# Two gated networks ended by halves, a channel scale multiplied into weights in an earlier stage, and two transposes moved in one queue

## The chip, the cores and the metric

The kernel is one program on all eight cores of one Trainium2 chip. Each core computes two of the sixteen sequences (512 rows of 256 channels) and reads all weights itself; the cores exchange nothing. The metric is the device time of one execution in microseconds, that of the slowest core.

## The reference, cut to what matters

```python
x = L0_attn_x                                                     # 16 sequences x 256 rows x 256 channels, fp32
x = _layernorm(x + _L0_attn_ref(x, Wqkv, Wproj))                  # causal softmax attention, 16 heads of 16
x = _layernorm(x + _L0_ffn_ref(x, gate_w, up_w, down_w, gate_s, up_s, down_s))
x = _layernorm(x + _L1_attn_ref(x, ...))                          # gated delta rule: 16 key heads, 32 value heads of 128
x = _layernorm(x + _L1_ffn_ref(x, packed 4-bit weights, scales))  # 2048 inner channels

def _L0_ffn_ref(...):                                             # 704 inner channels, weights -1, 0 or 1
    g = einsum('th,ih->ti', x, gate_w) * gate_s
    u = einsum('th,ih->ti', x, up_w) * up_s
    return einsum('ti,hi->th', silu(g) * u, down_w) * down_s      # down_s: one factor per output channel
```

## The kernel before

Five engines run queues written out by hand and meet through semaphores: TensorE (PE), VectorE (DVE), ScalarE (ACT), GpSimd (POOL) and SyncE (SP), which issues all DMAs. Each stage is a block of its own, and the next block starts when every engine is through. `X` holds the 512 rows as four tiles of 128 rows by 256 channels. `XT` is the same, turned (channels on partitions). `XH` and `XL` are its high and low parts: a product in float32 is made as three matmuls of rounded operands (high x high, high x low, low x high). ACT makes a high part by a copy that rounds, DVE or POOL the low part by a subtraction (L567, L568, L695, L103).

The stages, in order, with the functions that the change touches:

1. `softmax_attention` (blocks of two tiles, b = 0 and 1). 16 units of two heads each. `steps` (L151 on) lists the order for every engine. In `weigh(j)` TensorE crosses keys and queries, ACT takes the exponential, POOL masks the result by an `affine_select` (L223) and TensorE sums two units at a time when both are masked (L316; the sums of units 14 and 15 are issued in `weigh(17)`). After unit 13 comes `out_project(0)`: on POOL that is the power of the norm of the first two tiles (L74). Three copies that unpack the last network's weights ride on POOL behind units 1, 3 and 5. SP issues the loads of later stages (list `later`, semaphore `s_later`), the scale `ds` last.
2. `gated_ffn` "f0". For each of six slices of inner channels: six matmuls for the gate, six for up (L636), and, two slices later, twelve for down (L614), which add up in PSUM banks 4 to 7, one per row tile. The end: DVE scales the down sums by channel (L720) and adds them to X (L723), two tiles at a time, then `Norm` handles four tiles together: statistics (L59), mean and variance (L66), the sum with epsilon (L69), the power -0.5 on POOL (L74), rows (L81), transposes on TensorE into two banks (L90), copies on ACT to XT and XH (L97), the low part on DVE (L103).
3. `linear_attention`. Sixteen heads in a software pipeline, then `drain` for the last ones. For the last head the work is split into halves t = 0 and 1 (even and odd row tiles): DVE scales y (L1480), TensorE turns it (L1762), DVE gates it (L1487), ACT and DVE split it into high and low (L1240, L1491), TensorE multiplies by the output weights (twelve matmuls for each half, L1736), DVE adds to X (L1496). Then the norm, in two halves as well. DVE's order is fixed: scale half 1, low part of half 0, `next_low(0)`, gate half 1, add half 0, statistics of half 0, low part of half 1, and so on.
4. `gated_ffn` "f1", the same code with sixteen slices and four-bit weights; POOL multiplies them by their scales. Its end adds with one fused instruction for two tiles (L725), has no transposes, and SP stores X in two transfers, each behind two of the rows (L600).

In the profile digits are left out of names: `f_banks` belongs to f0 or f1 according to the time. "sa" is the softmax stage, "delta" the linear one. L520 and L902 are where waits at the blocks' bounds are recorded.

## Time and profile before

| | |
|---|---|
| three runs, us | 785.80, 777.73, 781.43 (median 781.43) |
| profiled execution, its own time | 786.79 |
| its span (slowest core, core 1) | 785.1 |
| spans of cores 0 to 7 | 768.9, 785.1, 778.6, 771.2, 773.0, 773.7, 771.2, 770.0 |
| granted clock, cores 0 to 7 | 0.941, 0.925, 0.924, 0.939, 0.934, 0.934, 0.941, 0.941 |
| busy on core 1: PE, PEld, DVE, ACT, POOL | 699.4, 599.3, 587.6, 437.4, 371.9 |

```profile
## 2 busy tenths in 40 slices
PE   5999595588999999999999999999999988849996
PEld 4666384467888888888888888888888877737885
DVE  2654245877898989989899898998989874465554
ACT  1323352455666766766667666676765665424441
POOL 2322242543274564745747456474564543325540
PEclk9956797878999999999999999999999999968998
DMA  8700001112112031020210203203021014800000
```

The page's second part cuts the span into 40 slices of 19.6 us; a digit is the busy share of an engine in tenths, PEclk the clock granted to TensorE in tenths of its full rate. On core 1 the softmax stage fills the first 91 us, f0 ends at 131, linear attention at 707, f1 at 785. TensorE is busy nearly all the time in the long middle; at the seams between the stages its share falls.

### The profile page before, as it was taken

Reading aid. Unit: us, or ns where it says so; the run is one execution under the profiler, and the core shown is the slowest. Engines: PE = TensorE matmul, PEld = TensorE weight load, DVE = VectorE, ACT = ScalarE, POOL = GpSimd, SP = SyncE. Lnnn points to the kernel's source line nnn. Section 1 sums busy time; section 2 is a strip of 40 time slices with the busy share of each in tenths; the row PEclk is TensorE's granted clock in tenths of the full one; section 3 lists DMA queues with packets and bytes.
Section 4 is the critical chain, followed back from the end, with each engine's and each line's share of the span. In section 5 each row is a group of like instructions: output and inputs, shape, how many; then the busy total and the mean of one; then the engine's idle time right before and its main releaser. Section 6 shows DMA issues by size and latency. Waiting matters only on the chain. (4 is left out here: it accounts for less than half of the span.)

```text
span 785.1 us, 16041 instructions; the slowest of 8 cores (768.9 to 785.1 us)
## 1 busy us (share of the span) xinstructions
PE 699.4 (89%) x6185; PEld 599.3 (76%) x6185; DVE 587.6 (75%) x1097; ACT 437.4 (56%) x987; POOL 371.9 (47%) x365
## 2 busy tenths in 40 slices
PE   5999595588999999999999999999999988849996
PEld 4666384467888888888888888888888877737885
DVE  2654245877898989989899898998989874465554
ACT  1323352455666766766667666676765665424441
POOL 2322242543274564745747456474564543325540
PEclk9956797878999999999999999999999999968998
DMA  8700001112112031020210203203021014800000
GB/s 250 227 3 0 1 1 28 31 42 68 32 51 83 1 83 61 23 82 1 83 54 29 82 2 82 62 22 82 2 82 42 14 29 73 116 1 0 2 1 28
DMA packets 22987, 38.36 MB, mean 49 GB/s; under 512 B 4800, under 2 KB 11008, under 8 KB 22144
## 3 DMA queue, kind: packets, MB, share of 16 engines
q1 hardware_dynamic: 22912, 37.34, 18.1%
q8 instruction: 50, 0.82, 0.5%
q14 instruction: 25, 0.20, 0.1%
HBM read 36.74 MB, written 0.59 MB: 48 GB/s over the span
## 5 line engine op out<-in xcount | busy, mean ns | idle before, releaser
L1407 DVE SCALAR_TENSOR_TENSOR conv_out<-delta_banks,taps_head,conv_out 128x510 f32<-128x510 f32 (+2 forms) x192 | 139.5, 739 | 6.3 <-ACT conv_out L1211 4.3
L1524 DVE TENSOR_TENSOR y<-delta_banks,c_level 128x512 f16<-128x512 f32 x112 | 77.3, 690 | 27.4 <-PE delta_banks L1791 25.4
L1109 POOL TENSOR_TENSOR y_cols_low<-XT,y_cols_high 128x1024 fp32r<-128x1024 f32 x14 | 33.2, 2370 | 79.5 <-ACT y_cols_high L1235 79.5
L1434 DVE TENSOR_TENSOR delta_matrices<-delta_banks,decay 128x768 f32<-128x768 f32 x64 | 58.2, 953 | 16.5 <-PE delta_banks L1719 15.2
L1307 ACT ACTIVATE x<-delta_banks 128x512 f16<-128x512 f32 x80 | 47.6, 595 | 30.0 <-PE delta_banks L1809 29.9
L1677 PE MATMUL delta_banks<-XT_high,w_kqv_high 128*128 128x512 f32 x128 | 56.4, 440 | 6.0 <-PEq L520 3.5
L1211 ACT ACTIVATE conv_out<-delta_banks,taps_head 128x512 f32<-128x512 f32 x64 | 43.9, 685 | 27.9 <-PE delta_banks L1677 27.9
L1808 PEld LDWEIGHTS delta_banks<-y,t 128*128 128x128 f16 x640 | 45.0, 103 | 16.5 <-issue 9.7
L1808 PE MATMUL delta_banks<-y,t 128*128 128x64 f16 x640 | 52.1, 198 | 3.5 <-DVE y L1524 3.1
L1419 DVE TENSOR_TENSOR_SCAN decay<-decays_spread,decay_seeds 128x256 f32<-128x256 f32 x60 | 55.1, 918 | 0.0
L1312 ACT ACTIVATE t<-delta_banks 128x512 f16<-128x512 f32 x80 | 48.2, 602 | 11.1 <-PE delta_banks L1809 11.1
L1677 PE MATMUL delta_banks<-XT_high,w_kqv_low 128*128 128x512 f32 x128 | 51.8, 405 | 0.0
L1677 PE MATMUL delta_banks<-XT_low,w_kqv_high 128*128 128x512 f32 x128 | 51.7, 404 | 0.0
L1809 PE MATMUL delta_banks<-t,y 128*128 128x64 f16 x640 | 51.4, 198 | 0.0
L1248 ACT ACTIVATE conv_out<-conv_out 128x512 f32<-128x512 f32 x64 | 41.3, 645 | 16.0 <-DVE conv_out L1407 16.0
L1093 POOL TENSOR_TENSOR qk_squares<-conv_out 128x512 f32<-128x512 f32 x32 | 33.3, 1040 | 29.1 <-ACT conv_out L1248 29.1
L1150 POOL TENSOR_SCALAR_AFFINE_SELECT m<-delta_matrices 128x512 f16<-128x512 f32 x32 | 19.6, 637 | 57.0 <-DVE delta_matrices L1434 57.0
L1736 PE MATMUL delta_banks<-w_out_high,y_cols_high 128*128 128x256 f32 x128 | 38.7, 302 | 8.6 <-DVE y_cols_low L1491 4.5
L1828 PE MATMUL delta_banks<-w_solved,delta_matrices 128*128 128x128 f32 x256 | 36.5, 285 | 9.5 <-DVE w_solved L1546 9.5
L1809 PEld LDWEIGHTS delta_banks<-t,y 128*128 128x128 f16 x640 | 43.9, 101 | 0.2
L1101 POOL TENSOR_TENSOR qk_rnorm<-qk_norm,c_mhalf 128x4 f32<-128x4 f32 x32 | 33.6, 1052 | 20.1 <-ACT qk_norm L1252 20.1
L1828 PEld LDWEIGHTS delta_banks<-w_solved,delta_matrices 128*128 128x128 f32 x256 | 31.1, 191 | 13.0 <-DVE w_solved L1546 12.9
(249 smaller groups left out, 2247.3 us busy)
## 6 DMA issues: line engine op xcount, KB each, us to landing
w_kqv_head<-in_w_in SPq DMA_DIRECT2D x16, 512.0 KB, 7.2
decays_spread<-decay_scratch SPq DMA_DIRECT2D x15, 512.0 KB, 6.2
w_z_head<-in_w_in SPq DMA_DIRECT2D x16, 256.0 KB, 3.1
w_out_head<-in_w_out SPq DMA_DIRECT2D x16, 256.0 KB, 6.5
up_words<-in_pg SPq DMA_DIRECT2D x1, 1024.0 KB, 9.5
up_words<-in_pu SPq DMA_DIRECT2D x1, 1024.0 KB, 12.8
up_words<-in_pd SPq DMA_DIRECT2D x1, 1024.0 KB, 14.1
delta_matrices<-in_sg SPq DMA_DIRECT2D x8, 128.0 KB, 5.7
```

What stands on the lines that cost most here:

```text
L1211: a.activation(cv[:, ct, :], bank[:, PB[ct], :], ACT.Copy, scale=cw[:, m % 2, ct, 3:4]).then_inc(s["conv_scaled"], 1)
L1248: a.activation(cv[:, ct, :], cv[:, ct, :], ACT.Silu).then_inc(s["silu_done"], 1)
L1307: a.activation(halves(flat(X16), lv, 0), packed(bank[:, XB[0], :], lv), ACT.Copy).then_inc(s["x_kept"], 1)
L1312: a.activation(halves(flat(T16), lv, 1), packed(bank[:, XB[1], :], lv), ACT.Copy).then_inc(s["t_kept"], 1)
L1407: v.scalar_tensor_tensor(acc[:, :, lag:256], raw[:, :, 0:256 - lag], cw[:, m % 2, ct, 3 - lag:4 - lag], acc[:, :, lag:256], ALU.mult, ALU. ...
L1419: v.tensor_tensor_scan(D[:, k, 0:256], by[:, k, :], seed[:, k, 0:256], 0.0, ALU.mult, ALU.add)
L1434: v.tensor_tensor(MP2[:, m % 3, 2 * b:2 * b + 2, part, :], bank[:, keys_bank(m, b, part), 0:384].unsqueeze(1).to_broadcast([P, 2, 384]), D ...
L1524: v.tensor_tensor(Y16[:, lv, :, :].rearrange("p g (b two s) -> p g b two s", two=2, s=1 << lv)[:, :, :, 0, :], bank[:, YB, :].rearrange("p ...
L1677: ins = t.matmul(bank[:, PB[ct], :], a[:, kk, ct * P:ct * P + P], b[:, kk, :], start=kk == 0 and k == 0, stop=kk == 1 and k == 2)
L1808: t.matmul(packed(bank[:, XB[0], o:o + 64], lv), T16[:, g, blocks[k]], halves(Y, lv, 0), start=True, stop=True)
L1809: last = t.matmul(packed(bank[:, XB[1], o:o + 64], lv), Y, halves(T16[:, g, blocks[k]], lv, 1), start=True, stop=True)
L1828: last = t.matmul(bank[:, to, blocks[k]], lhs(k), rhs[:, blocks[k]], start=True, stop=True)
```

## The change

It does three things.

- In both gated networks the norm at the end has two groups of two tiles in place of one of four. DVE adds, takes statistics and variance for the first half, then for the second; POOL computes two powers; rows, transposes (now in banks 0 and 1 for the first half, 2 and 3 for the second), copies and low parts go by half, too. ACT's order is XT of half 0, XH of half 0, XT of half 1, XH of half 1.
- The scale of f0's down product leaves its end: the down weights are multiplied by it, six slices of up to 128x256, by POOL in the softmax stage, behind the masks of units 10 to 15, after a wait for all later loads. Both networks' ends then use the fused addition (L725).
- In the last head of linear attention TensorE turns half 1 ahead of the product of half 0.

```diff
 def softmax_attention(..., packed, values, to_scale):      # POOL, in weigh(j), after the mask and the joins
+                if UNITS - len(to_scale) <= j < UNITS:
+                    weights, by = to_scale[j - UNITS + len(to_scale)]
+                    pool.wait_ge(s_later, 16 * len(later))
+                    g.tensor_tensor(weights, weights, by, ALU.mult)
...
 def gated_ffn(...):
-        norm = Norm(ctx, nc, name + "_norm", 4)
+        norm = Norm(ctx, nc, name + "_norm", 2, groups=2)
-        tail_banks = bank[:, 0:2, :]
+        tail_banks = [bank[:, 2 * u:2 * u + 2, 0:256] for u in range(2)]
...
-            norm.gpsimd_rstd(nc, pool, c["mhalf"], 0)
+            for u in range(2):
+                norm.gpsimd_rstd(nc, pool, c["mhalf"], u)
...
-                norm.tensor(nc, pe, X, tail_banks, c["ident"], 0, odd_even)
+                for u in range(2):
+                    norm.tensor(nc, pe, X, tail_banks[u], c["ident"], u, odd_even)
...
-                norm.scalar(nc, act, tail_banks, (XT, XH), 0)
+                for u in range(2):
+                    norm.scalar(nc, act, tail_banks[u], XH, u, XT)
...
             for half in range(2):
                 dve.wait_ge(s["down_half"], half + 1)
-                tiles = slice(2 * half, 2 * half + 2)
-                src, rows = bank[:, 4 + 2 * half:6 + 2 * half, 0:256], X[:, tiles, :]
-                if down_scale is not None:
-                    v.tensor_tensor(scaled[:, tiles, :], src, down_scale[:, :].unsqueeze(1).to_broadcast([P, 2, 256]), ALU.mult).then_inc(s["scaled"], 1)
-                    dve.wait_ge(s["scaled"], half + 1)
-                    src = scaled[:, tiles, :]
-                    v.tensor_tensor(rows, src, rows, ALU.add).then_inc(s["res"], 1)
-                else:
-                    v.scalar_tensor_tensor(rows, src, whole_scale, rows, ALU.mult, ALU.add).then_inc(s["res"], 1)
-            dve.wait_ge(s["res"], 2)
-            norm.vector_stats(nc, dve, X, 0)
-            norm.vector_var(nc, dve, 0)
-            norm.vector_rows(nc, dve, X, 0)
+                src, rows = bank[:, 4 + 2 * half:6 + 2 * half, 0:256], X[:, 2 * half:2 * half + 2, :]
+                v.scalar_tensor_tensor(rows, src, whole_scale, rows, ALU.mult, ALU.add).then_inc(s["res"], 1)
+                dve.wait_ge(s["res"], half + 1)
+                norm.vector_stats(nc, dve, X, half)
+                norm.vector_var(nc, dve, half)
+            for half in range(2):
+                norm.vector_rows(nc, dve, X, half)
             if out is None:
-                norm.vector_low(nc, dve, tail_banks, XH, XL, 0)
+                for half in range(2):
+                    norm.vector_low(nc, dve, tail_banks[half], XH, XL, half)
...
 linear_attention, drain on TensorE:
                 y_turn_last(0)
+                y_turn_last(1)
                 out_product_last(0)
-                y_turn_last(1)
                 out_product_last(1)
...
 program: the six slices and the scale
+                              [(wd[0:m, i, :], ds[0:m, :]) for i, m in enumerate([P] * 5 + [64])])
```

## Rows read from the trace of the kernel before

**Rows 1.** Busy us by stretch and engine, PEclk, DMA: core 1, then core 0.

```profile
60.00:75.00 15.00, 15.00 (x88) 9.87 (x86) 5.09 (x12) 5.18 (x8) 2.63 (x4) 0.56 0.00 1
...
60.00:75.00 15.00, 8.21 (x56) 4.63 (x48) 6.15 (x19) 3.28 (x6) 2.65 (x4) 0.85 0.01 2
```

**Rows 2.** Timeline, first gated network's end: start, us, instruction, [idle before, releaser].

```profile
119.71 0.69 DVE L720 TENSOR_TENSOR f_down_scaled<-f_banks,f_ds 128x512 f32<-128x512 f32 x1 [1.55 <-PE f_banks L614]
...
121.77 0.69 DVE L723 TENSOR_TENSOR X<-f_down_scaled,X 128x512 f32<-128x512 f32 x1
...
124.59 1.01 POOL L74 TENSOR_TENSOR f_norm_rstd<-f_norm_var_eps,c_mhalf 128x4 f32<-128x4 f32 x1 [7.92 <-DVE f_norm_var_eps L69]
...
125.64 1.38 DVE L81 TENSOR_SCALAR X<-X,f_norm_mean_var,f_norm_rstd 128x256 f32<-128x256 f32 x4 [1.12 <-POOL f_norm_rstd L74]
...
126.11 1.97 PE L90 MATMUL f_banks<-c_ident,X 128*128 128x128 f32 x8 [5.72 <-DVE X L81]
...
130.08 1.22 DVE L103 TENSOR_TENSOR XT_low<-f_banks,XT_high 128x1024 fp32r<-128x1024 f32 x1 [3.06 <-ACT XT_high L97]
...
131.62 0.77 PE L1677 MATMUL delta_banks<-XT_high,w_kqv_high 128*128 128x512 f32 x1 [3.55 <-PEq L520]
```

**Rows 3.** Timeline, second gated network's end.

```profile
776.58 1.41 DVE L725 SCALAR_TENSOR_TENSOR X<-f_banks,X 128x512 f32<-128x512 f32 x2 [1.41 <-PE f_banks L614]
...
781.17 1.38 DVE L81 TENSOR_SCALAR X<-X,f_norm_mean_var,f_norm_rstd 128x256 f32<-128x256 f32 x4 [1.12 <-POOL f_norm_rstd L74]
```

**Rows 4.** Timeline, end of the softmax stage, two tiles at a time.

```profile
85.10 0.75 DVE L59 BATCH_NORM_STATS2 sa_norm_stats<-X 128x6 f32<-128x256 f32 x2
...
86.42 0.70 POOL L74 TENSOR_TENSOR sa_norm_rstd<-sa_norm_var_eps,c_mhalf 128x2 f32<-128x2 f32 x1 [8.41 <-DVE sa_norm_var_eps L69]
...
87.16 0.74 DVE L81 TENSOR_SCALAR X<-X,sa_norm_mean_var,sa_norm_rstd 128x256 f32<-128x256 f32 x2 [0.82 <-POOL sa_norm_rstd L74]
...
88.84 0.60 ACT L97 ACTIVATE XT_high<-sa_banks 128x512 fp32r<-128x512 f32 x1 [6.55 <-PE sa_banks L90]
```

**Rows 5.** Timeline, softmax stage, masks of units 11, 14 and 15.

```profile
63.35 0.73 POOL L223 TENSOR_SCALAR_AFFINE_SELECT sa_exps<-sa_exps 128x512 f32<-128x512 f32 x1 [1.56 <-ACT sa_exps L410]
...
76.74 1.27 POOL L223 TENSOR_SCALAR_AFFINE_SELECT sa_exps<-sa_exps 128x512 f32<-128x512 f32 x2
...
76.81 1.35 DVE L81 TENSOR_SCALAR X<-X,sa_norm_mean_var,sa_norm_rstd 128x256 f32<-128x256 f32 x2 [0.40 <-POOL sa_norm_rstd L74]
...
78.58 0.86 PE L316 MATMUL sa_banks<-sa_exps,sa_v_rows 128*32 128x256 f32 x16
```

**Rows 6.** Timeline, a power beside a DVE subtraction.

```profile
698.69 0.68 DVE L1500 TENSOR_TENSOR w_kqv_low<-w_kqv_head,w_kqv_high 128x512 fp32r<-128x512 f32 x1
...
698.86 1.07 POOL L74 TENSOR_TENSOR out_norm_rstd<-out_norm_var_eps,c_mhalf 128x2 f32<-128x2 f32 x1 [7.66 <-DVE out_norm_var_eps L69]
```

**Rows 7.** POOL groups by shape: count | busy us, mean ns | idle before.

```profile
L568 POOL TENSOR_TENSOR f_down_low<-f_wd,f_down_high 128x256 fp32r<-128x256 f32 x5 | 4.2, 830 | 0.0
```

**Rows 8.** The tile of the down scale: durations ns, starts us; landing.

```profile
L212 SPq DMA_DIRECT2D f_ds<-in_ds x1: 4496/4496/4496, 29.5 to 29.5; - x1
...
DMA to landing us min/median/max: 12.1/12.1/12.1
```

**Rows 9.** Timeline of core 0's POOL, mask of unit 12.

```profile
54.36 0.64 POOL L223 TENSOR_SCALAR_AFFINE_SELECT sa_exps<-sa_exps 128x512 f32<-128x512 f32 x1 [0.91 <-ACT sa_exps L410]
```

**Rows 10.** Timeline, last head of linear attention.

```profile
690.19 0.69 DVE L1480 TENSOR_TENSOR y_rows<-delta_banks,o_gain 128x512 f32<-128x512 f32 x1
...
691.85 0.55 PE L1736 MATMUL delta_banks<-w_out_high,y_cols_high 128*128 128x256 f32 x1 [4.46 <-DVE y_cols_low L1491]
...
694.54 1.05 PE L1762 MATMUL delta_banks<-c_ident,y_rows 128*128 128x128 f32 x4
...
696.36 0.68 DVE L1496 TENSOR_TENSOR X<-delta_banks,X 128x512 f32<-128x512 f32 x1
```

**Rows 11.** Busy time by stretch, core 1, start of the second gated network.

```profile
707.00:720.00 13.00, 12.48 (x52) 10.29 (x53) 7.32 (x12) 5.99 (x12) 9.00 (x10) 0.82 0.00 0
```

More of the change, by code:

```diff
@@ L91, in tensor, with scalar @@
         last.then_inc(self.s_turned, 1)
-    def scalar(self, nc, act, pair, columns, u):
+    def scalar(self, nc, act, pair, XH, u, XT=None):
         act.wait_ge(self.s_turned, u + 1)
-        for out in columns:
-            last = nc.scalar.activation(self.part(out, u), self.turned(pair), ACT.Copy)
-        last.then_inc(self.s_high, 1)
+        if XT is not None:
+            nc.scalar.activation(self.part(XT, u), self.turned(pair), ACT.Copy)
+        nc.scalar.activation(self.part(XH, u), self.turned(pair), ACT.Copy).then_inc(self.s_high, 1)
     def vector_low(self, nc, dve, pair, XH, XL, u):
@@ L106, in turned, with softmax_attention @@
         return self.part(pair, 0) if self.strided else pair
-def softmax_attention(nc, c, X, XT, XH, XL, xT, w_qkv, w_proj, NB, constants, later, s_later, packed, values):
+def softmax_attention(nc, c, X, XT, XH, XL, xT, w_qkv, w_proj, NB, constants, later, s_later, packed, values, to_scale):
     H = 16
@@ L505, in _, with gated_ffn @@
             steps(score, turn, weigh, nothing, out_project, turn_rows, low_rows)
-def gated_ffn(nc, name, c, X, XT, XH, XL, wgu, wd, scaled_by, sizes, func, gate_scale, up_scale, down_scale, odd_even, out, s_stored, ahead=None, ready=None):
+def gated_ffn(nc, name, c, X, XT, XH, XL, wgu, wd, scaled_by, sizes, func, gate_scale, up_scale, odd_even, out, s_stored, ahead=None, ready=None):
     IT = len(sizes)
@@ L529, in gated_ffn @@
         dH, dL = sb("down_high", [P, RING, 256], F32R), sb("down_low", [P, RING, 256], F32R)
-        norm = Norm(ctx, nc, name + "_norm", 4)
-        names = "w_scaled w_high w_low gated upped gate_kept inter h_high h_low down down_half scaled res passed ahead_high".split()
+        norm = Norm(ctx, nc, name + "_norm", 2, groups=2)
+        names = "w_scaled w_high w_low gated upped gate_kept inter h_high h_low down down_half res passed ahead_high".split()
         s = {k: ctx.enter_context(nc.semaphore(f"{name}_s_{k}")) for k in names}
         block = ctx.enter_context(nc.Block())
-        tail_banks = bank[:, 0:2, :]
+        tail_banks = [bank[:, 2 * u:2 * u + 2, 0:256] for u in range(2)]
         READY = 0 if ready is None else 2
-        if down_scale is not None:
-            scaled = sb("down_scaled", [P, 4, 256])
         if scaled_by is not None:
@@ L1994, in program @@
             softmax_attention(nc, c, X, XT, XH, XL, a["xT"], a["w_qkv0"], a["w_proj0"], NB, [const(k) for k in ("ident", "causal", "parity")], later, s_later,
-                              (a["pg"], a["pu"], a["pd"]), values)
-            gated_ffn(nc, "f0", c, X, XT, XH, XL, wgu, wd, None, [P] * 5 + [64], ACT.Silu, gs, us, ds, False, None, None,
+                              (a["pg"], a["pu"], a["pd"]), values,
+                              [(wd[0:m, i, :], ds[0:m, :]) for i, m in enumerate([P] * 5 + [64])])
+            gated_ffn(nc, "f0", c, X, XT, XH, XL, wgu, wd, None, [P] * 5 + [64], ACT.Silu, gs, us, False, None, None,
                       ahead=(w_kqv[:, :, :], w_high[:, :, :], w_low[:, :, :]))
@@ L2010, in program @@
                              NH, NB // 2, (values[:, 0:2, :, :], scales, s_first, 16 * 16))
-            gated_ffn(nc, "f1", c, X, XT, XH, XL, values[:, 0:2, :, :], values[:, 2, :, :], (scales, s_scales, 16 * 8), [P] * 16, ACT.Gelu_apprx_tanh, None, None, None,
+            gated_ffn(nc, "f1", c, X, XT, XH, XL, values[:, 0:2, :, :], values[:, 2, :, :], (scales, s_scales, 16 * 8), [P] * 16, ACT.Gelu_apprx_tanh, None, None,
                       True, out, s_out, ready=(w_high, w_low))
```

5 lines of the change are left out of this document (2 added, 3 removed).

## The prediction, made before the changed kernel ran

> **What bounds the kernel now.** I read five views, in this order: the spans of the cores, the granted clock by stretch of two cores, the timeline where one stage hands over to the next, the tile that holds the down scale, and the POOL groups of the softmax stage.
>
> The time is that of the slowest of eight cores. In the profiled execution core 1 took 785.1 us, core 0 only 768.9. The difference is TensorE's clock, not other work: between 60 and 75 us core 1 was granted 0.56, core 0 0.85 [rows 1]. Every core passes the same four stages in series, so what an edit saves at a seam between stages is saved on each core, whichever is slowest. All edits but one lie at such seams, where the chain goes from engine to engine and mostly one works at a time. In the first gated network's end, TensorE has nothing between the last down matmul (about 120.4) and the first transpose at 126.11, and the next stage's first matmul comes at 131.62, 0.32 behind the end of the last DVE instruction (130.08 + 1.22) [rows 2]. The chain of waits for the whole kernel ends in the second gated network: there TensorE is the bound, and whatever starts it earlier ends it earlier.
>
> **End of the first gated network.** Before: two scalings and two additions, 119.71 to 122.46 (121.77 + 0.69), statistics of four tiles, a power over four columns of 1.01, four rows to 127.02 (125.64 + 1.38), eight transposes of 0.25 each to 128.08, two ACT copies of 1,024 columns in the 2.0 up to XL's start at 130.08, and XL to 131.30 [rows 2]. After, half 1 sets the end. DVE: addition of half 0, 119.71 + 0.70 = 120.41 (the fused form's 0.70 is in the other network's end [rows 3]). Its statistics, aggregation and variance take what they take for two tiles in the softmax stage, 86.42 - 85.10 = 1.32 up to the power's start, thus about 1.25 of DVE [rows 4]: 121.68. Addition of half 1 to 122.38, statistics and variance so that its power can start at 123.73; power 0.70, gap 0.04, two rows 0.74 [rows 4]: rows end at 125.2, against 127.02. The rows of half 0 (0.74) fit in while POOL makes the power of half 1. Transposes of half 0 then run from 124.1, those of half 1 from 125.1 to 126.2 at the slow price of 0.25. ACT makes four copies of 512 columns, 0.60 alone [rows 4] and, by half of the wide ones, little over 0.5 in a row; from 125.3 on the last ends at about 127.4. XL of half 0 is hidden beside them; that of half 1 takes 0.69: end at 128.1. **Gain 3.2**, if nothing collides. The ACT order XT0, XH0, XT1, XH1 is late next: without it the last XL would start some 0.5 sooner.
>
> One collision is likely. POOL's power of half 1 now runs beside DVE's rows of half 0. The rows of the trace show both kinds of harm: two normalising rows take 1.35 beside a POOL instruction [rows 5] and 0.74 alone [rows 4]; a two-column power takes 1.07 when a DVE subtraction of SBUF tiles runs as it starts [rows 6] and 0.70 otherwise [rows 4]. So up to 0.4 is lost here: 2.8 to 3.2, and I take 3.1. The Trainium skill ("SBUF — State Buffer", section "SBUF: two separate sides") says DVE and GpSimd share one port pair as an exclusive lock, held for the whole instruction. By that rule both ends pay the collision in full, and the sum below would be 4.2 instead of 4.7.
>
> **Scaling in the softmax stage.** Six POOL multiplications, each behind the mask of units 10 to 15. Nearest price: a 128x256 subtraction on POOL, mean 0.83 [rows 7]. That it could gain anything here is excluded: it is added work. The added wait is for all later loads. The scale, the last of them, was issued at 29.5 and landed 12.1 later [rows 8]; the mask of unit 11 starts at 63.35 on core 1 [rows 5] and that of unit 12 at 54.36 on core 0 [rows 9], so even there some 10 us lie between. So the wait costs nothing, and nothing queued on POOL behind it is held; no DMA is issued or moved. Units 10 to 13: before its next mask POOL idles 1.56 on core 1 [rows 5] and 0.91 on core 0 [rows 9], which is the cover; without it each would put 0.8 on the wait of TensorE's sums. Only unit 14's counts: masks 14 and 15 ran back to back, 76.74 to 78.01, and TensorE's sums that need mask 15 started at 78.58 [rows 5]. With a multiplication of 0.7 to 0.83 between them mask 15 ends at 78.7 to 78.85, and the sums start about 0.2 to 0.3 later, on the chain to the end of the stage. Beside DVE's rows it can be 1.2: then 0.7. **Loss 0.25**, bounds 0 to 0.7. Unit 15's multiplication lies before a power that comes 8 us later, so it is free. Splitting the scaled weights costs nothing: low parts were computed and multiplied before too.
>
> **Last head's halves.** TensorE's order becomes turn 0, turn 1, product 0, product 1. Before: y of half 1 is scaled at 690.88 (690.19 + 0.69), but its transposes start only at 694.54, behind the twelve matmuls of product 0 from 691.85. They take 1.05, then DVE gates half 1 and only then adds product 0, at 696.36 [rows 10]. After: the transposes run from 690.95 to 692.0 (at the slow price; about 0.6 if the clock is still high), product 0 from 692.0 instead of 691.85, to 694.9. DVE gates half 1 meanwhile, at 692.35, behind two subtractions. The addition starts at 694.95. What waits behind it on DVE: statistics, the low half of y, product 1. All move by 696.36 - 694.95 = 1.4; with fast transposes 1.55. y's high half is ready at 693.8, so the DVE order, addition first, is what is late next. **Gain 1.45**, bounds 1.2 to 1.6. The rest of the stage hangs on this chain and shifts with it.
>
> **End of the second network.** Before: additions from 776.58 to 777.99, and the four rows from 781.17 to 782.55 [rows 3], as in the other end. After: addition 0 to 777.28, its statistics to 778.55, addition 1 to 779.25, power at 780.6 for 0.70, last two rows to 782.05. Gain 0.5 without the collision, 0.05 with it in full. **I take 0.35.** The first store leaves earlier but is not last; removing half of a serial chain is nearly paid for by statistics that no longer follow both additions.
>
> **Sum.** 3.1 + 1.45 + 0.35 - 0.25 = 4.65. Against the profiled execution's own 786.79 this is 782.1. The three shown runs have their median at 781.43, 5.4 below that execution; they differ by up to 8 us through the clock that some core gets, which the edits do not touch. Taken from the median: 776.8.
>
> **Rivals.**
> 1. *The clock takes it back.* Each seam makes TensorE idle, and its clock is at the lower of its levels, 1.2 GHz, at the restart: in the first 13 us of the second gated network 0.82 was granted [rows 11]. If the clock rises no earlier though work starts earlier, the work pulled forward runs at half rate: half of 3.1 at one seam and half of the 1.45 at the other, 2.3 lost. Time 779.1. For: both restarts are at the low level. Against: TensorE's idle stretches become shorter, and a shift could as well bring the rise sooner relative to the work. Chance 0.17.
> 2. *The clock gives more.* With turn 1 at 690.95, TensorE's idle stretch before the products shortens from 4.5 to 3.5. If the clock then stays high, the 24 matmuls of the two products take half of 0.22 each (twelve take 694.54 - 691.85 = 2.7 [rows 10]), 2.6 saved, and of the 2.3 that the restart of the second network loses (0.18 of 13 us [rows 11]) half is got back. Time 773.0. Chance 0.15.
> 3. *Slower.* The multiplications delay masks in units 10 to 15 on a core whose clock is high; TensorE's gaps grow and its clock falls there, as it did on core 1. Place: units 10 to 13 of the softmax stage. Price: core 1 was granted 0.56 where core 0 had 0.85 [rows 1], so up to a third of 15 us, 5; with the 0.7 of the upper bound 5.7, against 4.9 saved elsewhere. It decides when one multiplication takes longer than the 0.91 that POOL idles before a mask on core 0 [rows 9]; 0.83 is close. Time 782.2. Against: a core whose clock is low already has nothing more to lose, and it was the slowest. Chance 0.05.
> 4. *A seam does not move.* If addition and transposes of a half collide in PSUM or DVE gates half 1 late, the 1.45 vanish: 778.3. Chance 0.08.
>
> **How the numbers follow.** The forecast has 0.55, the rivals 0.17, 0.15, 0.05 and 0.08. About 1% is what a measurement of this kernel can tell from no change: faster means under 773.6, slower over 789.2. The scatter of a median of few runs, where the shown ones span 8 us, puts roughly 2.5 on either side of each case. So faster by over 1%: 0.1 from the forecast, 0.09 from rival 2, 0.01 from the rest: 0.20. Slower by over 1%: 0.03. Within: 0.77. The range takes in the clock's rivals and the bounds of the terms (3.5 to 5.3): 772 to 781.
>
> **What would show it.** The stretch from the last down matmul to the next stage's first matmul 8.1 instead of 11.2; L103 there twice with 512 columns; three POOL instructions between masks 14 and 15 and the sums; L1762 in one run of eight before L1736; from y scaled (690.88) to the second network's first matmul 15.2 instead of 16.6; L81 of half 0 at over 0.41 each if the collision is real. Wrong would be: the softmax stage over 1 us longer on like clocks, or both networks starting at the same distance as before.

## The result and the profile after

Twenty executions of each kernel on one chip have a median of 774.58 us for the changed kernel and of 779.07 for the kernel before. Some executions are disturbed, with the cores of one die or both some per cent longer at a lower clock; without them (16 and 18 are left) the medians are 772.70 and 778.93, and every ratio, median and count of cores from here on leaves them out. The ratio is 0.9917, with a 95% interval of 0.9893 to 0.9942. The gain is thus 6.2 us by these medians, or 0.8% by the ratio, a little under the 1% that the prediction set as the bound of faster. A second set of runs on another chip gave 774.85 against 779.63, ratio 0.9932 (0.9905 to 0.9959). The time of 776.8 was forecast from a median of 781.43 with a gain of 4.65. The profiled execution took 775.13.

The spans of three cores, with the granted clock:

```profile
core 0: 773.2 us, clock 0.931
...
core 2: 765.3 us, clock 0.943
...
core 5: 773.4 us, clock 0.931
```

Cores 0 and 5 stand 6.5 to 11 us above the six others (762.6 to 766.7). The time of this execution is set by such a core (experiment 4). The table measures the seams on all eight cores, each from an instruction on one side to one on the other, so that the clock of the long middle does not enter.

| stretch | before | after | forecast gain | measured |
|---|---|---|---|---|
| f0: last down matmul to the next stage's first matmul | 11.23 to 11.24 | 7.80 to 7.82 | 3.1 | 3.41 |
| last head: y of half 1 scaled to f1's first matmul | 16.62 to 16.64 | 14.18 to 14.20 on four cores, 14.76 to 14.95 on four | 1.45 | 2.4 or 1.7 to 1.9 |
| f1: its first matmul to its first addition | 68.6 to 69.07 | 68.5 to 68.6 or 69.3 to 69.6 | 0 | |
| f1: first addition to the last scaled row | 5.97 | 5.46 to 5.48 | 0.35 | 0.50 |
| softmax: first power to the sums of units 14 and 15 | 2.52 | 2.74 | -0.25 | -0.22 |

A second profile of the changed kernel, taken for experiment 4, repeats the f0, f1 end and softmax rows on every core. In its last head all eight cores took 14.17 to 14.20, and f1 up to its first addition 68.5 to 68.6 on seven and 70.0 on one. So how many cores lie on either side differs from one execution to the next.

The first network's end on core 2, the timeline of the four engines in turn: start, us, instruction, idle time before it and what ended it.

```profile
106.44 0.69 DVE L722 SCALAR_TENSOR_TENSOR X<-f_banks,X 128x512 f32<-128x512 f32 x1 [1.55 <-PE f_banks L616]
...
108.31 0.68 DVE L722 SCALAR_TENSOR_TENSOR X<-f_banks,X 128x512 f32<-128x512 f32 x1
...
110.17 0.73 DVE L81 TENSOR_SCALAR X<-X,f_norm_mean_var,f_norm_rstd 128x256 f32<-128x256 f32 x2
111.18 0.73 DVE L81 TENSOR_SCALAR X<-X,f_norm_mean_var,f_norm_rstd 128x256 f32<-128x256 f32 x2 [0.27 <-POOL f_norm_rstd L74]
...
113.92 0.69 DVE L103 TENSOR_TENSOR XT_low<-f_banks,XT_high 128x512 fp32r<-128x512 f32 x1 [0.32 <-ACT XT_high L98]
...
108.48 0.69 POOL L74 TENSOR_TENSOR f_norm_rstd<-f_norm_var_eps,c_mhalf 128x2 f32<-128x2 f32 x1 [5.08 <-DVE f_norm_var_eps L69]
...
110.35 0.79 POOL L74 TENSOR_TENSOR f_norm_rstd<-f_norm_var_eps,c_mhalf 128x2 f32<-128x2 f32 x1 [1.17 <-DVE f_norm_var_eps L69]
...
111.79 0.60 ACT L97 ACTIVATE XT<-f_banks 128x512 f32<-128x512 f32 x1 [6.32 <-PE f_banks L90]
...
110.64 2.12 PE L90 MATMUL f_banks<-c_ident,X 128*128 128x128 f32 x8 [3.53 <-DVE X L81]
...
114.93 0.76 PE L1676 MATMUL delta_banks<-XT_high,w_kqv_high 128*128 128x512 f32 x1 [2.17 <-PEq L524]
```

Measured from the first addition, the rows end at +5.47 (111.18 + 0.73 - 106.44), against +5.49 in the forecast. The power of half 1 ran beside the rows of half 0 (110.35 to 111.14 beside 110.17 to 110.90), but took 0.79, where the power of half 0, beside the second addition, took 0.69. The rows stayed at 0.73, as alone [rows 4]: the collision cost 0.1, not 0.4. The next stage then starts at +8.49. The forecast's sum, without its rounding for the collision, was +8.7: its transposes began 0.2 late, since it had half 0's at +4.4 and they ran from +4.2. These rows answer to [rows 2].

The last head, on core 2 and then on core 0: the two additions on DVE, the first transpose of half 1, each product's first matmul after the idle time, and the network's first matmul.

```profile
674.69 1.11 PE L1761 MATMUL delta_banks<-c_ident,y_rows 128*128 128x128 f32 x4 [3.55 <-DVE y_rows L1479]
...
678.42 0.69 DVE L1495 TENSOR_TENSOR X<-delta_banks,X 128x512 f32<-128x512 f32 x1 [1.67 <-PE delta_banks L1735]
...
680.60 0.36 PE L1735 MATMUL delta_banks<-w_out_high,y_cols_high 128*128 128x256 f32 x1 [2.21 <-issue]
...
682.78 0.69 DVE L1495 TENSOR_TENSOR X<-delta_banks,X 128x512 f32<-128x512 f32 x1
...
688.83 1.19 PE L638 MATMUL f_banks<-XT_high,w_kqv_high 128*128 128x512 f32 x2 [1.68 <-PEq L901]
...
684.88 0.69 DVE L1495 TENSOR_TENSOR X<-delta_banks,X 128x512 f32<-128x512 f32 x1 [1.77 <-PE delta_banks L1735]
...
687.05 0.55 PE L1735 MATMUL delta_banks<-w_out_high,y_cols_high 128*128 128x256 f32 x1 [2.21 <-issue]
...
689.99 0.69 DVE L1495 TENSOR_TENSOR X<-delta_banks,X 128x512 f32<-128x512 f32 x1 [0.76 <-PE delta_banks L1735]
...
695.74 1.19 PE L638 MATMUL f_banks<-XT_high,w_kqv_high 128*128 128x512 f32 x2 [1.68 <-PEq L901]
```

y of half 1 was scaled at 674.63 on core 2 and at 680.98 on core 0. The transposes of half 1 start 0.06 later on both, behind 3.55 of idle TensorE and ahead of product 0: the turn's new place. The first addition comes at +3.8 and +3.9, before it came at +5.48 (696.36 - 690.88) [rows 10]. The two cores part at product 1: on core 2 the first seven of its twelve matmuls follow each other every 0.12 us, on core 0 all of them every 0.21, so the second addition comes 4.36 behind the first on core 2 (and waits for nothing) and 5.11 behind it on core 0, where it waits 0.76 for TensorE. The granted clock says why, in windows of busy us by engine (the PEclk is the third number from the end), core 2 then core 0:

```profile
680.00:684.00 4.00, 3.04 (x16) 2.60 (x16) 3.34 (x10) 0.33 (x1) 1.07 (x1) 0.69 0.00 0
...
688.00:700.00 12.00, 11.17 (x48) 9.27 (x49) 7.63 (x12) 5.53 (x11) 8.80 (x10) 0.84 0.01 1
...
686.00:690.00 4.00, 2.95 (x14) 2.98 (x15) 2.62 (x10) 0.00 (x0) 1.07 (x1) 0.50 0.00 0
...
694.00:706.00 12.00, 10.32 (x35) 8.19 (x35) 6.54 (x11) 6.13 (x12) 6.91 (x8) 0.72 0.01 1
```

Core 0 ran product 1 wholly at the lower level, 1.2 GHz, and was also granted less in the network's first 12 us: 0.72 against 0.84. It has the later start and the longer network (69.6 against 68.6 from its first matmul to its first addition). From y scaled to f1's first addition, core 2 took 82.8 us, core 0 84.3 and the kernel before 85.2 to 85.7.

The softmax stage on core 0, POOL behind the first power:

```profile
60.23 0.72 POOL L74 TENSOR_TENSOR sa_norm_rstd<-sa_norm_var_eps,c_mhalf 128x2 f32<-128x2 f32 x1 [1.71 <-DVE sa_norm_var_eps L69]
60.92 0.64 POOL L223 TENSOR_SCALAR_AFFINE_SELECT sa_exps<-sa_exps 128x512 f32<-128x512 f32 x1
61.52 0.76 POOL L229 TENSOR_TENSOR f_wd<-f_wd,f_ds 128x256 f32<-128x256 f32 x1
62.24 0.69 POOL L223 TENSOR_SCALAR_AFFINE_SELECT sa_exps<-sa_exps 128x512 f32<-128x512 f32 x1
62.90 0.73 POOL L229 TENSOR_TENSOR f_wd<-f_wd,f_ds 64x256 f32<-64x256 f32 x1
...
62.98 0.86 PE L320 MATMUL sa_banks<-sa_exps,sa_v_rows 128*32 128x256 f32 x16
```

Unit 14's multiplication (0.76) lies between masks 14 and 15, and the sums start 0.22 later than before. The four ahead of it took 0.89, 1.16, 1.16 and 0.72 on this core, yet the power of the first two tiles starts at 58.7 to 60.6 on the eight cores, against 59.5 to 61.5 on seven cores before (76.1 on core 1, whose clock had fallen): within this scatter of 2 us no delay shows.

### The profile page after: what moved, and what is told of

It is laid out like the page before. It is cut to its first block and busy times, and to the rows that moved or that the text cites. A ratio compares the mean times of both kernels' runs of the same rounds, so it can differ in the third digit from the quotient of the medians.

```text
span 773.4 us, 16052 instructions; the slowest of 8 cores (762.6 to 773.4 us)
## 1 busy us (share of the span) xinstructions
PE 697.7 (90%) x6185; PEld 600.5 (78%) x6185; DVE 591.1 (76%) x1098; ACT 438.6 (57%) x989; POOL 378.9 (49%) x373
```

## Experiments

Runs on one chip share its executions of the kernel before. Seam times are from the profiles of all eight cores.

**1. The two parts of the network's end, each alone.** The first kernel keeps the scale in the softmax stage and goes back to one norm of four tiles; the second keeps the halves, scales at the end again, and has the old order of turns.

```diff
# first
-        norm = Norm(ctx, nc, name + "_norm", 2, groups=2)
+        norm = Norm(ctx, nc, name + "_norm", 4)
...
# second
+                    v.tensor_tensor(part, src, down_scale..., ALU.mult).then_inc(s["scaled"], 1)
+                    dve.wait_ge(s["scaled"], half + 1)
+                    v.tensor_tensor(rows, part, rows, ALU.add).then_inc(s["res"], 1)
...
                 y_turn_last(0)
-                y_turn_last(1)
                 out_product_last(0)
+                y_turn_last(1)
                 out_product_last(1)
```

> The changed kernel with the norms at both networks' ends by four tiles again; scale in the softmax stage and turned halves kept. Intervals, on all eight cores. My theory (each saving is a piece of a serial chain, and they add up): last down matmul to the next stage's first matmul 9.9, as only the two scalings, 1.35, are gone from 11.23 (changed kernel 7.82); second network's end from first addition to last row back at 5.97 (5.47 changed). Softmax stage and last head as in the changed kernel: sums 2.74 after the power's start, y scaled to the second network 14.2 or 14.8 to 14.95. Rival (the 3.41 saved at the first end came mainly from ACT and DVE working on different halves, the scalings were hidden behind the second half's matmuls): 11.2 to 10.9.

> The changed kernel with the down scale back at the end (multiplied there by halves, the softmax stage without multiplications) and the old order of turning. My theory: last down matmul to next stage 7.82 + 1.4 = 9.2 (two scalings of 0.69 come back, one for each half, both on DVE's chain); sums 2.52 after the power's start, as before the change; y scaled to the second network 16.6 on all cores; second network's end 5.47. Rival for the last head (the 1.7 to 2.4 gained there came from the clock and not from the order): 14.2 to 14.9 here too, as the start is shifted alike.

Measured: the seam behind f0 took 9.89 to 9.90 with the norm by four and 9.25 to 9.27 with the scale at the end, 11.23 with both as before, 7.81 with neither. So the moved scale is worth 1.33 alone and the halves 1.97 alone; together they give 3.41, almost the sum. f1's end was 5.96 with the norm by four and 5.47 with halves. With the old order of turns, y scaled to f1's first matmul went back to 16.62 to 16.64 on seven cores (15.99 on one), and without multiplications the sums came at +2.52 again. Each has one execution that can be compared: 776.07 for the first, 780.92 for the second. What each edit does at its seam is shown by these two kernels; what it is worth in the whole time is not.

**2. The reordering on DVE, with the multiplications earlier.** The prediction named DVE's fixed order as what is late next. This kernel makes y's low half 1 before the first addition, and both statistics before both pairs of rows. To be rid of the 0.22, it also put the multiplications behind units 7 to 12.

```diff
-                if UNITS - len(to_scale) <= j < UNITS:
-                    weights, by = to_scale[j - UNITS + len(to_scale)]
+                if 7 <= j < 7 + len(to_scale):
+                    weights, by = to_scale[j - 7]
...
                 gated_last(1)
+                y_low_last(1)
                 add_out_last(0)
                 dve.wait_ge(s["added"], N * 2 - 1)
                 after.vector_stats(nc, dve, X, 0)
-                y_low_last(1)
                 after.vector_var(nc, dve, 0)
                 next_low(1)
-                after.vector_rows(nc, dve, X, 0)
                 add_out_last(1)
                 dve.wait_ge(s["added"], N * 2)
                 after.vector_stats(nc, dve, X, 1)
                 after.vector_var(nc, dve, 1)
-                after.vector_low(nc, dve, after_banks[0], XH, XL, 0)
+                after.vector_rows(nc, dve, X, 0)
                 after.vector_rows(nc, dve, X, 1)
+                after.vector_low(nc, dve, after_banks[0], XH, XL, 0)
```

> The changed kernel with two further orders: the six multiplications ride behind the masks of units 7 to 12, and in the last head DVE makes the low part of half 1 ahead of the addition of half 0 and takes both halves' statistics before the rows. My theory (DVE's fixed order is what is late next in the last head): sums 2.52 after the power's start, 0.22 regained; product 1 starts 3.6 after y is scaled instead of 6.0, and y scaled to second network is 12.4 to 12.9 instead of 14.2 to 14.95. Together 2 us, 0.25%, ratio to the kernel before 0.989. Rival (the norm's chain of half 1 is limited by the products and POOL's powers, not by DVE's order): 13.8 to 14.5, ratio as the changed kernel's, 0.992.

> As e3, with TensorE kept busy at the seams by 128-column products of the identity that nobody reads: 20 behind the softmax stage's last projection, 24 and 10 around the transposes of the first network's end, 24 before the last head's second turn, 14 before and 8 behind the transposes there. Theory A (the lower clock at each restart is on the chain): the clock stays at 2.4 GHz at the restarts; last down matmul to next stage 7.2 to 7.5 instead of 7.8, y scaled to second network 11.5, next stage's first six matmuls 1.4 instead of 2.6, second network's start to its first addition 67.5 instead of 68.5 to 69.6; in all 4 to 6 us less than e3, ratio 0.983. Rival B (transposes and a few matmuls at the slow clock are hidden behind DVE and ACT, and the added work is in the way): equal to e3 within 1 us, or slower.

The seam shrank a little more than forecast, to 12.07 to 12.64, and the sums came at +2.52 again. But the kernel lost everything: ratio 1.0023 (0.9980 to 1.0067), where 0.989 was expected. Seven of eight cores left the softmax stage at 83.7 to 86.5 instead of 74.5 to 78.5. Core 0 by windows, then POOL and DVE around the multiplication behind unit 7:

```profile
46.00:50.00 4.00, 2.43 (x33) 1.50 (x30) 3.86 (x21) 1.41 (x3) 1.92 (x3) 0.98 0.00 0
50.00:62.00 12.00, 12.00 (x76) 7.91 (x76) 8.02 (x15) 4.23 (x6) 5.46 (x9) 0.50 0.01 1
...
44.59 0.72 POOL L229 TENSOR_TENSOR f_wd<-f_wd,f_ds 128x256 f32<-128x256 f32 x1
...
44.62 1.24 DVE L776 TENSOR_TENSOR f_values<-up_parts 128x512 int32<-128x512 int32 x1
```

The same windows and the same DVE instruction in the changed kernel, core 0:

```profile
46.00:50.00 4.00, 3.12 (x36) 2.03 (x34) 3.83 (x20) 1.20 (x2) 1.27 (x2) 1.00 0.02 4
50.00:62.00 12.00, 11.15 (x118) 7.78 (x114) 9.75 (x23) 6.59 (x10) 8.90 (x11) 1.00 0.00 1
...
44.41 0.68 DVE L776 TENSOR_TENSOR f_values<-up_parts 128x512 int32<-128x512 int32 x1
```

In units 7 to 9 DVE is nearly always busy (3.83 to 3.86 of 4 us), as it unpacks the last network's weights beside its maxima. A POOL multiplication that starts with such an instruction stretches it from 0.68 to 1.24. DVE's maxima come later by that, TensorE is busy for 2.43 of 4 us instead of 3.12, and its clock is at the lower level from 50 us on. By the Trainium skill ("SBUF — State Buffer", section "SBUF: two separate sides") a DVE instruction with two SBUF inputs, such as L776, and a GpSimd instruction shut each other out of a shared port pair for a whole instruction. By that rule, an estimate, L776 would wait from 44.62 to the multiplication's end at 45.31, 0.69; the 0.56 added is near that, while the 0.1 on the power in f0's end is far less.

The second kernel of the two added, on top, products of the identity that nothing reads in TensorE's idle stretches at the seams (20, 24, 10, 24, 14 and 8 of them). The same loss in the softmax stage stands in it (seven of eight cores at 83.7 or later), but its ratio was 0.9937 (0.9900 to 0.9973), where 0.983 was expected of theory A. F1's first matmul to its first addition took 67.2 on every core, and the linear body, from the stage's first matmul to the last y scaled, was 553 to 560, where the first kernel had 557 to 560 on seven cores and 569 on one. It also paid for groups that were too long: one such product is two matmul records of 0.12, so 24 take 5.6 us; the f0 seam was 9.14 instead of 7.82, the last one 13.15 instead of 12.07 to 12.64.

**3. Which of the two edits lost.** Four kernels: the DVE order alone; the same with unit 14's multiplication behind mask 15; the early multiplications alone; and early ones, but none behind unit 8.

```diff
# early ones but for unit 8, on the changed kernel
-                if UNITS - len(to_scale) <= j < UNITS:
-                    weights, by = to_scale[j - UNITS + len(to_scale)]
+                for n in {7: (0,), 9: (1,), 10: (2,), 11: (3,), 12: (4,), 13: (5,)}.get(j, ()):
+                    weights, by = to_scale[n]
```

> The changed kernel with one edit: in the last head VectorE makes the low parts of y's second half before it adds the first half's output, and both halves' additions and statistics stand before both halves' scaled rows. The multiplications stay behind units 10 to 15. Theory A (the reordering alone is a gain, and the loss of the earlier run with it came from the early multiplications alone): y scaled to the second network's first matmul 12.1 to 12.7 instead of 14.2 to 14.9 on all cores; the softmax stage ends at 74.5 to 78.5 as in the changed kernel, so the time is 1.5 to 2.5 us under the changed kernel's, ratio to the kernel before 0.989 or less. Theory B (the clock takes it back: the second network's body begins on a colder TensorE): the seam shrinks as in A, but from the second network's first matmul to its first addition it takes 1 to 2 us more than 68.5 to 69.6, ratio 0.991 to 0.993.

> The kernel with VectorE's order of the last head, and also the multiplication of unit 14 moved behind the mask of unit 15 (both last ones in a row there). Theory A: the sums of unit 15 start 2.52 us after the first power instead of 2.74, the network's first matmul comes 0.2 earlier against the first power (15.6 or 17.6 instead of 15.8 or 17.8), the second power is untouched since the two multiplications end 6 us before it; ratio 0.0003 under the kernel with the order alone, which the rounds can't tell. Theory B (the second multiplication behind the mask collides with VectorE's work of the output turns): the first network's start does not move earlier.

> The changed kernel with the six multiplications behind units 7 to 12 instead of 10 to 15, the last head as changed. Theory A (rival 3's mechanism at another place: the multiplication behind unit 8 delays VectorE or the mask of unit 9, TensorE's gap at 46 to 50 us grows by about 0.5, its clock falls at 50 us): the softmax stage ends at 83 to 87 us on most cores, the granted clock is 0.50 in 50 to 62; masks of units 8 and 9 are 3.13 apart. Theory B (the loss belonged to the chip or to the placement of code by the other edit): the stage ends at 74.5 to 78.5 as in the changed kernel.

> The same, but nothing behind unit 8: multiplications behind units 7, 9, 10, 11, 12 and 13. Theory A (unit 8's multiplication alone tips the clock): masks of units 8 and 9 are 2.6 apart again, the clock stays at 1.00 after 50 us and the stage ends at 74.5 to 78.5 on most cores. Theory B (any multiplication before unit 10 tips it, that of unit 7 or 9 as well): the stage ends at 83 to 87 again.

The order alone: 12.08 to 12.62, softmax stage as in the changed kernel, 772.68 against 779.89, ratio 0.9917 (0.9882 to 0.9952). Theory A had 0.989 or less, theory B 0.991 to 0.993; the interval holds both, so the time does not decide. With unit 14's multiplication moved too, the sums come at +2.52, both last multiplications run in a row without harm, and the ratio is 0.9885 (0.9847 to 0.9922), 769.31; the intervals of the two kernels overlap. The network's first matmul against the first power moved as expected on six cores (15.56 to 15.60 and 17.61 to 17.65 against 15.8 and 17.8), on two it came at 17.1 and 17.3. Theory B of the order, the network giving back 1 to 2 us, holds in part. From its first matmul to its first addition the mean of eight cores is 69.15 and 69.46 in these two kernels, against 68.97 and 68.75 in the two profiles of the changed one, while the seam shrank by 1.8 to 2.3 in the mean. Taken together, from y scaled to f1's first addition, both kernels took 81.4 to 81.8 on every core. The changed kernel took 82.7 to 82.8 on eleven of its sixteen cores and 84.2 to 84.3 on five. So these kernels gain 1.1 us on the former, where the network gives about 1 us back, and 2.6 on the latter.

The early multiplications alone lost on four of eight cores (83.1 to 85.7), without unit 8's on seven of eight (one execution each, 774.43 and 775.42). The two kernels with the multiplications in their late places, on the same chip, did not lose. So the placement is the cause, and the DVE order is not; but that unit 8's multiplication tips the clock by itself is refuted. In the kernel without it, core 0's windows show the clock falling still sooner:

```profile
46.00:50.00 4.00, 3.64 (x30) 2.48 (x32) 3.83 (x16) 1.19 (x2) 1.33 (x2) 0.69 0.01 4
50.00:62.00 12.00, 12.00 (x75) 7.93 (x72) 6.61 (x13) 4.61 (x7) 5.80 (x8) 0.50 0.00 0
```

Of the 40 cores in the five profiles with the multiplications behind unit 10 or later (the changed kernel twice, the two reordered ones, and the one with the norm by four) none left the stage after 79.1; of the 24 in the three with early ones and no identity products, 18 did. Which core falls is not settled by the busy time alone: core 0 with 2.43 of 4 us busy kept its clock in the kernel with early ones alone and lost it, with the same 2.43, in the first kernel of experiment 2. That the stretched DVE instructions are the way from the placement to the clock is therefore argued, not shown.

**4. The core that sets the time.** A histogram of all core spans has two groups: for the kernel before, on the chip of experiment 3, a median of 771.3 and 16 of 128 cores at 776 or more; for the changed kernel, in its first set, 765.3 and 12 of 128 at 770 or more. An execution with one of them lies some 6 us higher: 8 of the 16 of the changed kernel, at 773.8 to 775.9, where the others have 767.6 to 771.6. Nine cores in the profiles of seven kernels, the one before among them, took 565 us or more for the linear body where the others had 556 to 564, and on all nine the clock falls at the same place. Windows of core 0 (span 773.2), core 5 (773.4) and core 4 (764.5) in the changed kernel, then of core 2 (778.6) in the kernel before, whose stage starts 4 us later than core 0's:

```profile
624.00:644.00 20.00, 16.91 (x150) 14.90 (x150) 7.25 (x17) 7.81 (x15) 7.68 (x8) 0.66 0.05 14
...
624.00:644.00 20.00, 16.81 (x168) 15.23 (x168) 9.15 (x19) 8.83 (x23) 8.39 (x10) 0.83 0.05 14
...
624.00:644.00 20.00, 15.49 (x206) 13.79 (x205) 9.97 (x20) 12.87 (x31) 6.68 (x7) 1.00 0.24 52
...
628.00:648.00 20.00, 16.91 (x153) 14.90 (x152) 7.11 (x16) 7.92 (x15) 7.52 (x8) 0.66 0.05 14
```

The clock is at the lower level, 1.2 GHz, for 13.7 us there on eight of the nine and for 6.8 on core 5, in the step of the last head, where no next head's projections fill TensorE. A fall of 13.7 stands on two more cores, with bodies of 560.4 (identity products at its seams) and 563.8, and one of 6.8 on several with 557 to 563: the long fall goes with a long body, the short one mostly does not. Both kernels have the long one. The next four runs test this, and whether the seams' cost to the clock can be got back with groups that fit their gaps.

```diff
+def keep_busy(nc, bank, at, ident, n):
+    for _ in range(n):
+        nc.tensor.matmul(bank[:, at, 0:P], ident[:, :], ident[:, :], start=True, stop=True)
...
# at a seam
+                keep_busy(nc, bank, 0, c["ident"], 14)
                 for u in range(2):
                     norm.tensor(nc, pe, X, tail_banks[u], c["ident"], u, odd_even)
+                keep_busy(nc, bank, 4, c["ident"], 10)
...
# in the last step of the linear stage, five places
+                if n == N - 1:
+                    pe.wait_ge(s["mp_done"], N * 4)
+                fill(n, 3)
                 now(level_left, 1)
```

> The changed kernel itself, beside the three that follow on one chip. Ratio to the kernel before 0.990 to 0.993 as at first; spans of its cores lie around 765, and one core in ten lies at 772 to 775. Theory A for that tenth core: the clock falls near 628 us, at the step where the last head has no projections beside it, and stays low for some 14 us; theory B: such cores lose their time in the softmax stage. Its profile, if it holds such a core, shows which.

> The kernel with both reorderings (VectorE's in the last head, unit 14's multiplication behind the mask of unit 15), and in TensorE's idle stretches at the seams products of the identity that nothing reads: 13 after the softmax stage's last projection, 14 and 10 around the turns ahead of the linear stage, 15 between the turns of the last head's halves, 14 and 8 around those ahead of the second network. One is 0.23 us at the full clock, and each group ends ahead of the work that follows. Theory A (the seams' own idle time drops the clock, and the body behind a seam pays): seams as without them, 7.8 and 12.1; the second network's first matmul to its first addition 67.2 instead of 68.9 to 69.5, the linear body 554 to 560 instead of 559.5 to 562, cores around 758, ratio 0.981 to 0.985. Theory B (the clock pays back elsewhere, what is kept at one seam is lost a little later): the sum of the two bodies shrinks by less than 1 us and the ratio stays at 0.988 to 0.990.

> The kernel with both reorderings and, in the linear stage's last step alone, where no projections of a next head are left, 3, 2, 3, 2 and 3 such products in the gaps of 0.5 to 1.0 us. Theory A (the gaps of this step let the clock fall near 628 us on one core in ten, and that core sets the time of half of the executions): cores at 770 us and over vanish or fall to under 3 in 100, the median comes to 766 to 768 instead of 772.3, ratio 0.983 to 0.986. Theory B (the fall was decided before the step, by the work of 614 to 626 us): one core in ten still lies 7 us above the others, and the ratio stays at 0.988 to 0.990.

> Both sets of idle products together on the kernel with both reorderings. If both theories A hold: cores around 758 and none above 765, median 760 to 763, ratio 0.975 to 0.979. If they hold for the seams alone: 0.981 to 0.985. If for neither: 0.988 to 0.990.

| kernel | median us | ratio to before, 95% | median core span | cores of the upper group |
|---|---|---|---|---|
| before | 779.63 | 1 | 771.8 | 19 of 104, at 776 or more |
| changed | 774.85 | 0.9932 (0.9905 to 0.9959) | 765.9 | 15 of 80, at 770 or more |
| both reorderings, seams filled | 763.65 | 0.9815 (0.9772 to 0.9857) | 757.9 | 3 of 48, at 764 or more |
| both reorderings, last step filled | 767.10 | 0.9854 (0.9822 to 0.9886) | 763.6 | 0 of 32 |
| both reorderings, both filled | 761.70 | 0.9782 (0.9748 to 0.9815) | 756.9 | 0 of 32 |

The kernel with both reorderings and nothing filled was not run on this chip; on that of experiment 3 it had 0.9885 (0.9847 to 0.9922), a median core of 763.5, and 6 of 80 cores at 770 or more.

With the last step filled, the upper group is gone: no core of 64 lay there (the highest at 766.3, and 760.9 with both filled), where one in five to sixteen did without. Core 5 of the kernel with the last step filled alone, in the same stretch as above, and below it core 2 of the kernel with the seams filled alone, whose body took 566.0 and whose span was 766.6 where the others had 756.0 to 759.3:

```profile
624.00:644.00 20.00, 19.52 (x214) 17.60 (x213) 10.35 (x21) 10.31 (x23) 9.26 (x10) 1.00 0.06 15
...
624.00:644.00 20.00, 16.91 (x146) 14.64 (x143) 7.24 (x17) 8.85 (x17) 6.35 (x8) 0.66 0.05 14
```

With the seams filled, what theory A named came true: f1's first matmul to its first addition 67.2 on all cores instead of 68.9 to 69.6, linear bodies of 557.5 to 558.6 on the seven others instead of 558.3 to 562.2, and no delay at the seams, 7.83 and 12.15. The restarts behind f0 and ahead of f1, core 3, with seams filled, and below the kernel of experiment 3 with both reorderings alone:

```profile
104.00:116.00 12.00, 11.25 (x85) 10.02 (x85) 7.78 (x21) 3.05 (x7) 3.94 (x5) 1.00 0.09 19
...
684.00:698.00 14.00, 13.86 (x70) 11.71 (x71) 10.33 (x15) 7.37 (x15) 11.62 (x12) 1.00 0.00 0
...
104.00:116.00 12.00, 7.19 (x26) 5.89 (x27) 7.57 (x19) 3.00 (x6) 5.29 (x5) 0.60 0.16 44
...
685.00:699.00 14.00, 13.85 (x56) 11.38 (x57) 7.55 (x12) 6.93 (x15) 9.00 (x10) 0.81 0.01 1
```

The last kernel has the lowest ratio, 761.70 against 779.63. Its interval lies below those of the last step filled alone and of nothing filled, so the filled seams are a gain clear of the noise; the median core shows it, 756.9 against 763.6 with the last step filled alone. What the last step adds to the filled seams (0.9782 against 0.9815) or to nothing filled (0.9854 against 0.9885) lies within overlapping intervals: it shows in the upper group, and not in the time. The repeated profile of the changed kernel held no core of the upper group, so it tells nothing on its first question; the two filled kernels do.

## Why the prediction came out as it did

- **The bound: right.** What is saved at a seam is saved on each core. On the chip of experiment 4 the median core went from 771.8 to 765.9, 5.9 us, and the four terms as measured add up to 5.4 to 6.1 (3.41 + 1.7 to 2.4 + 0.50 - 0.22). The core that the prediction read as the slow one, core 1 with its low clock from 60 to 75 us, was an exception: no other profile with late or no multiplications has a core that left the softmax stage after 79.1, and the slowest core of seven other profiles is one of those of experiment 4, as is core 2 of that same profile (778.6).
- **First network's end: right in mechanism, 0.3 short.** 3.41 was measured for a term of 3.1 with bounds 2.8 to 3.2. Two thirds of it are the transposes of half 0, which started 0.2 earlier than the sum had them; 0.1 is the allowance for the collision. The rule of the exclusive port pair in the Trainium skill ("SBUF — State Buffer", section "SBUF: two separate sides") would have cost 0.4 at either end, as the prediction worked it out; here the power took 0.1 longer at either, and at this one ACT's four copies hid that. That section of the Trainium skill has the lock for DVE instructions with two SBUF inputs or in a two-port mode; the rows have one tensor as input, and no run here shows their mode. With 2.8 and 0.05 in place of 3.1 and 0.35 the prediction's sum by that rule is 4.05, not 4.2.
- **Second network's end: 0.50 for 0.35.** The value without the collision: its power, too, took 0.79, but began 0.1 sooner than in the sum.
- **Scaling in the softmax stage: -0.22 for -0.25.** Unit 14's multiplication is what counts, as said, and the others hid. Rival 3 did not come in this kernel, though two of the multiplications took 1.16, over the 0.91 named as its point of decision, so that point was wrong. The place was misjudged, too: on 18 of 24 cores the fall came when multiplications stood behind units 7 to 9, where DVE is full, and in the kernel of experiment 2 it took the whole gain.
- **The last head: a missed step.** The term was 1.45 with bounds of 1.2 to 1.6 and the claim that the rest of the stage hangs on this chain and shifts with it. The first addition moved by 1.6 to 1.7, but what follows did not merely shift: on four cores (on all eight in the second profile) TensorE was at the higher level for the start of product 1, and f1's first matmul came 2.4 earlier; on the other four, 1.7 to 1.9 earlier, as the last transposes took 0.83 to 1.02 instead of 1.13. The forecast took the clock's effects as rivals that hold everywhere or nowhere. They divided the cores: to f1's first addition four gained 2.5 to 3.0, the others 0.9 to 1.5, some of it taken back within f1 as rival 1 had it.
- **The time.** The gain of 4.65 was too small by about 1 us: the terms as measured give 5.4 to 6.1, the ratio stands for 6.5 with an interval of 4.5 to 8.3, and the medians that are compared moved by 6.2 here and by 4.8 in the set of experiment 4, where the median core moved by 5.9. That the first two medians of the result, 774.58 and 779.07, lie 4.5 apart, close to 4.65, is chance. Of 776.8 the larger part of the miss is its base: 781.43 was the median of three executions and lay 2.4 above that of twenty. The median of executions also moves with how many of them hold a core of the upper group. The fall behind that group stands in both kernels' profiles, at the same step, which the edits do not touch.
- Two views named in advance read as said: L103 twice at 512 columns, and TensorE's idle time ahead of the last head's products down to 3.55. The rows of half 0 took 0.73 for two, under the 0.41 each that was named as the sign of the collision, and it was small. The turns are not one run of eight: half 0 is turned 3.55 before half 1, both ahead of product 0.

## What to carry over

Cost a seam edit at the seam, on all cores, between two instructions next to it. At f0's end this interval repeats to 0.02 us, where the whole time scatters by 8; at the last head it falls into two groups by the clock, so take it up to the next stage's first addition as well, or what the clock takes back goes unseen. In a kernel whose slowest core is set by the clock, look for the stretches in which TensorE has gaps. Filling those at the seams with products that end before the real work is due took the median core from 763.6 to 756.9 here (both with the last step filled), about as much as the whole change (771.8 to 765.9). A "free" instruction on POOL is free only where DVE is not full at the same time.

## What the runs showed of the hardware

- In the softmax stage a POOL multiplication of 128x256 in float32 took 0.72 to 1.16 us. One that took 0.72 started with a DVE instruction on two SBUF inputs, which went from 0.68 to 1.24. A power over two columns beside two normalising rows went only from 0.69 to 0.79, and the rows not at all.
- Around f0's end, with its idle stretch of TensorE (3.53 ahead of the transposes in the changed kernel), 0.60 was granted over 12 us; with identity products in that stretch 1.00. The same products ahead of f1 kept 1.00 over its first 14 us, worth 2 us in a network of 69.
- A fall of the clock in one step of the linear stage, on one core in five to sixteen, costs that core some 6 to 9 us, and the executions that hold such a core some 6 us; with thirteen identity products in its gaps, 3 us of TensorE, none of 64 cores had it. Why a given core falls and another with the same program does not stays open.
